# Cross-attention over 16 batches on one core: end batches' moves over several queues, a third early projection tile, and a new order of work in the head and the tail

### What does this kernel compute?

```
x, ctx: 16 batches of (256 channels, 512 positions), float32
layer 0:  g = g_w ctx + g_b;  theta = theta_w x + theta_b;  phi = phi_w ctx + phi_b   (128 channels)
          y = g (phi^T theta) / 512                         (no softmax)
          x1 = batchnorm(w_w y + w_b) + x
layer 1:  q = Wq x1 + bq;  k = Wk ctx + bk   (64 channels);  v = Wv ctx + bv   (256 channels)
          attn = softmax(q^T k) over the 512 keys, for each of 512 queries
          out = v attn^T + x1
```

### What was edited?

- Batches 0 and 14: the sixteen quadrant moves are issued by more than one engine: batch 0 eight by SyncE and eight by GpSimd, batch 14 six by SyncE, five by ScalarE, five by GpSimd. The loop's batches keep SyncE alone.
- Head: projection tile 0 of the next batch is made one slot earlier, in slots -1 and 0 (tiles 2 and 3 were already). VectorE instead of ScalarE takes the high part of the context of batch 2. SyncE loads that context before it spreads the keys of batch 0. The lists of slots 0 and 1 get a new order.
- Tail: in the last slot TensorE does the high-part products of batch 14 first and its low-part products after; VectorE takes one of the four low parts; the PSUM pairs of the last batch's halves are swapped; ScalarE saves batch 14's high parts among the exponentials, not after them.
- Loop: `product_mt` waits on a semaphore that counts phi and g alone; keys and queries are projected one behind the other; VectorE turns tile 2 ahead of the low part of theta; the cuts of `attend` move.

```diff
-        half_pv_ps = [[pv_ps[0], pv_ps[1]], [s_ps[2], s_ps[3]]]
+        half_pv_ps = [[s_ps[2], s_ps[3]], [pv_ps[0], pv_ps[1]]]
...
+        def quad_home(b, q, m):
+            return pt_raw[b.parity][m * BLOCK:(m + 1) * BLOCK, q]
+        def quad_turned(q, m):
+            return turned[q * BLOCK:(q + 1) * BLOCK, m].rearrange("p i j n -> p i (j n)")
+        def quads_of(b, queue):
+            quads = [(q, m) for q in range(QUADS) for m in range(QUADS)]
+            if is_slot(b, 0):
+                parts = {"sync": quads[:8], "gpsimd": quads[8:]}
+            elif is_slot(b, B - 2):
+                parts = {"sync": quads[:6], "scalar": quads[6:11], "gpsimd": quads[11:]}
+            else:
+                parts = {"sync": quads}
+            return parts.get(queue, [])
+        def wait_moved(eng, b):
+            whole = 16 * QUADS * QUADS
+            short = 16 * len(quads_of(b, "gpsimd")) if is_slot(b, B - 2) else 0
+            eng.wait_ge(pt_moved[b.parity], (b.pair() + 1) * whole - short)
+            if is_slot(b, 0) or is_slot(b, B - 2):
+                eng.wait_ge(pool_moved[0 if is_slot(b, 0) else 1], 16 * len(quads_of(b, "gpsimd")))
...
-                for q in range(QUADS):
-                    for m in range(QUADS):
-                        sp.dma_start(pt_raw[b.parity][m * BLOCK:(m + 1) * BLOCK, q],
-                                     turned[q * BLOCK:(q + 1) * BLOCK, m].rearrange("p i j n -> p i (j n)")
-                                     ).then_inc(pt_moved[b.parity], 16)
+                for q, m in quads_of(b, "sync"):
+                    sp.dma_start(quad_home(b, q, m), quad_turned(q, m)
+                                 ).then_inc(pt_moved[b.parity], 32 if is_slot(b, 0) else 16)
...
                 if is_slot(b, -1):
+                    load_ctx(b.plus(3))
                     spread_k(b.plus(1))
-                    load_ctx(b.plus(3))
                     load_x(b.plus(3))
                     spread_k(b.plus(2))
...
+            def move_quadrants(b):
+                pool.wait_ge(turned_done, count(b, NT, NT))
+                for q, m in quads_of(b, "gpsimd"):
+                    pool.dma_start(quad_home(b, q, m), quad_turned(q, m)).then_inc(pool_moved[0 if is_slot(b, 0) else 1], 16)
             def save_pt_low(d):
-                for i in range(NT):
+                for i in range(NT - 1 if is_slot(d, B - 2) else NT):
...
+                if is_slot(b, 0) or is_slot(b, B - 2):
+                    move_quadrants(b)
...
+            def move_quadrants(b):
+                act.wait_ge(turned_done, count(b, NT, NT))
+                for q, m in quads_of(b, "scalar"):
+                    act.dma_start(quad_home(b, q, m), quad_turned(q, m)).then_inc(pt_moved[b.parity], 16)
...
                 elif is_slot(b, 0):
-                    split_high(b.plus(2))
+                    save_v_high(a, 0)
                     exponential(b, 0)
                     exponential(b, 1)
-                    save_v_high(a, 0)
+                    save_v_high(a, 1)
+                    exponential(b, 2)
+                    save_theta_high(a)
+                    exponential(b, 3)
+                    save_mt(a)
+                    normalise(b, 2)
+                    save_v_high(a.plus(1), 2)
+                    save_t1_high(a)
+                    normalise(b, 3)
+                    save_v_high(a.plus(1), 3)
+                    split_x_high(b.plus(2))
+                    save_q(a)
+                    save_k(a.plus(1))
+                    save_v_high(a.plus(1), 0)
+                elif is_slot(b, 1):
+                    exponential(b, 0)
+                    exponential(b, 1)
                     save_v_high(a, 1)
                     exponential(b, 2)
                     exponential(b, 3)
                     save_theta_high(a)
+                    save_mt(a)
                     normalise(b, 2)
+                    save_t1_high(a)
                     normalise(b, 3)
-                    save_mt(a)
...
+                    for i in range(NT):
+                        save_pt_high(d, i)
                     split_high(b.plus(2))
                     split_x_high(b.plus(2))
                     save_q(a)
                     save_k(a.plus(1))
                 elif is_slot(b, B - 1):
+                    save_pt_high(d, 0)
+                    save_pt_high(d, 1)
                     exponential(b, 0)
+                    save_pt_high(d, 2)
                     exponential(b, 1)
-                    save_pt_high(d, 0)
+                    save_pt_high(d, 3)
                     exponential(b, 2)
                     exponential(b, 3)
-                    for i in range(1, NT):
-                        save_pt_high(d, i)
                     normalise(b, 2)
                     normalise(b, 3)
                     save_pt_high_half(b, 0)
...
@@ vector @@
+            def split_high(b):
+                dve.wait_ge(ctx_loaded[b.parity], (b.pair() + 1) * 16)
+                nc.vector.tensor_copy(ctx_h[b.parity][:], ctx_sb[b.parity][:]).then_inc(ctx_h_done, 1)
...
-                return nc.vector.tensor_tensor(phig[a.parity][:, j, :], pgv_bank(j)[:, 0:PG], bpg, ALU.add)
+                nc.vector.tensor_tensor(phig[a.parity][:, j, :], pgv_bank(j)[:, 0:PG], bpg, ALU.add).then_inc(phig_saved, 1)
...
+            def save_last_pt_low(d):
+                i = NT - 1
+                dve.wait_ge(pth_saved, count(d, NT, NT))
+                nc.vector.tensor_tensor(pt_l[d.parity][:, i, :].rearrange("p (q n) -> p q n", q=QUADS), raw_tile(d, i),
+                                        pt_h[d.parity][:, i, :].bitcast(F32).rearrange("p (q n) -> p q n", q=QUADS),
+                                        ALU.subtract).then_inc(ptl_last_saved, 1)
...
+                    split_high(a.plus(2))
                 elif is_slot(b, 0):
-                    for j in range(NT):
-                        row_max(b, j)
+                    row_max(b, 0)
+                    row_max(b, 1)
                     save_pgv(a, 0)
+                    row_max(b, 2)
+                    save_pgv(a, 1)
+                    row_max(b, 3)
                     row_inverse(b, 0)
-                    save_pgv(a, 1)
+                    save_theta_low(a)
+                    row_inverse(b, 1)
                     normalise(b, 0)
                     normalise(b, 1)
-                    row_inverse(b, 1)
-                    save_theta_low(a)
+                    save_t1_low(a)
                     turn(b, 0)
                     turn(b, 1)
-                    save_t1_low(a)
+                    for c in range(CK):
+                        save_x1(a, c)
                     turn(b, 2)
                     turn(b, 3)
                     save_pgv(a.plus(1), 2)
                     save_pgv(a.plus(1), 3)
-                    for c in range(CK):
-                        save_x1(a, c)
+                    save_pgv(a.plus(1), 0)
...
                 elif is_slot(b, B - 1):
                     for j in range(NT):
...
                     row_inverse(b, 0)
                     normalise(b, 0)
                     normalise(b, 1)
+                    save_last_pt_low(d)
                     row_inverse(b, 1)
+                    save_pt_low_half(b, 0)
                     save_out(d, 0)
-                    save_pt_low_half(b, 0)
+                    save_pt_low_half(b, 1)
                     save_out(d, 1)
-                    save_pt_low_half(b, 1)
                     for h in range(2):
                         for c in range(CK):
                             save_out_half(b, h, c)
...
                     save_pgv(a, 2)
                     turn(b, 1)
                     save_pgv(a, 3)
+                    turn(b, 2)
                     save_theta_low(a)
-                    turn(b, 2)
                     turn(b, 3)
                     save_t1_low(a)
                     save_out(d, 0)
...
@@ tensor @@
             def product_mt(a):
-                if is_at_most(a, 0):
-                    pe.wait_ge(first_phig_saved, 1)
+                if is_early(a):
+                    pe.wait_ge(pgv_saved, count(a, NT, NT))
                 else:
-                    pe.wait_ge(pgv_saved, count(a, NT, NT))
+                    pe.wait_ge(phig_saved, count(a, NT, NT))
...
+            def attend_step(d, c, i, n, first, last):
+                if first and is_slot(d, B - 2):
+                    pe.wait_ge(out_saved, count(d.plus(-1), CK, c + 1))
+                elif first:
+                    pe.wait_ge(pgv_saved, count(d.plus(2), NT, pgv_place(d.plus(2), 2 + c)))
+                if c == 0 and n == 0:
+                    pe.wait_ge(pth_saved, count(d, NT, i + 1))
+                if c == 0 and n == 2 and is_slot(d, B - 2) and i == NT - 1:
+                    pe.wait_ge(ptl_last_saved, 1)
+                elif c == 0 and n == 2:
+                    pe.wait_ge(ptl_saved, count(d, NT, i + 1))
```

(86 more changed lines are left out.)

### Where does the old version spend its time?

One profiled execution on the slowest core, in us unless ns is written; L12 is line 12 of the kernel. 1 busy time (PEld: TensorE's weight loads), 2 busy tenths in 40 slices (PEclk: granted clock), 3 DMA queues, 4 the chain that ended last, 5 costly groups with the idle time before them and its releaser, 6 DMA issues.

```text
span 323.2 us, 5711 instructions
## 1 busy us (share of the span) xinstructions
PE 305.1 (94%) x1811; PEld 219.2 (68%) x1811; DVE 219.1 (68%) x436; ACT 198.2 (61%) x457; POOL 150.5 (47%) x95
## 2 busy tenths in 40 slices
PE   8997759999999999999999999999999999999396
PEld 4766437776767777676767677676777767675186
DVE  4767774785849587585949678584958768595333
ACT  5578463774848566674857577484956668480621
POOL 0532227174653818265562817465381827550320
PEclk9999998999999999999999999999999999999789
DMA  7350355444656446473645646473645546433302
GB/s 268 122 166 16 74 136 153 120 166 104 185 142 187 133 110 210 101 231 93 203 115 140 190 102 219 106 227 95 181 138 141 179 103 219 106 106 81 116 32 97
DMA packets 28322, 45.34 MB, mean 140 GB/s; under 512 B 5904, under 2 KB 6672, under 8 KB 28304
## 3 DMA queue, kind: packets, MB, share of 16 engines
q1 hardware_dynamic: 28016, 45.05, 47.8%
q10 hardware_dynamic: 288, 0.07, 0.1%
HBM read 17.83 MB, written 8.39 MB: 81 GB/s over the span
## 4 chain that ended last, share of the span: by engine, by line
PE 65%; DVE 15%; SPq 6%; issue 5%; ACT 5%; DMA 3%; POOL 1%; DVEq 0%
PE pv_ps L972 24%; PE ring_ps L825 14%; PE pv_ps L825 6%; SPq L299 5%; PE ring_ps L903 5%; DVE negmax L630 5%; PE s_ps L944 4%; DVE phig L651 3%; DVE v_l L654 3%; PE ring_ps L839 3%; DVE turned L646 2%; PE s_ps L931 2%; PE ring_ps L912 2%; DMA pt_raw<-turned 1%; DMA ctx_sb<-ctx_dram 1%
## 5 line engine op out<-in xcount | busy, mean ns | idle before, releaser
L369 POOL TENSOR_TENSOR pt_l<-pt_raw,pt_h 128x512 fp32r<-128x512 f32 x60 | 76.6, 1290 | 119.8 <-ACT pt_h L453 118.4
L679 DVE SCALAR_TENSOR_TENSOR out_sb<-pv_ps,vec,x 128x512 f32<-128x512 f32 x30 | 22.5, 751 | 59.4 <-PE pv_ps L972 59.4
L972 PE MATMUL pv_ps<-pt_h,v_h 128*128 128x512 f32 x120 | 48.7, 406 | 7.7 <-ACT pt_h L453 7.7
L442 ACT ACTIVATE s_ps<-s_ps,negmax 128x512 f32<-128x512 f32 x60 | 40.0, 668 | 24.7 <-DVE negmax L630 24.7
L972 PE MATMUL pv_ps<-pt_h,v_l 128*128 128x512 f32 x120 | 53.8, 448 | 0.0
L972 PE MATMUL pv_ps<-pt_l,v_h 128*128 128x512 f32 x120 | 50.7, 422 | 0.8 <-POOL pt_l L369 0.6
L359 POOL TENSOR_TENSOR x_l<-x_sb,x_h 128x1024 fp32r<-128x1024 f32 x16 | 38.3, 2395 | 16.9 <-DVE x_h L580 10.7
L353 POOL TENSOR_TENSOR ctx_l<-ctx_sb,ctx_h 128x1024 fp32r<-128x1024 f32 x15 | 36.0, 2398 | 21.8 <-ACT ctx_h L414 21.8
L630 DVE TENSOR_REDUCE negmax<-s_ps 128x1 f32<-128x512 f32 x64 | 39.8, 684 | 8.9 <-PE s_ps L944 8.9
L453 ACT CAST pt_h<-pt_raw 128x512 fp32r<-128x512 f32 x60 | 37.3, 627 | 7.6 <-DMA pt_raw<-turned 7.6
L646 DVE STREAM_TRANSPOSE turned<-s_ps 128x512 f32<-128x512 f32 x60 | 40.2, 692 | 0.0
(11 more groups left out here) (124 smaller groups left out, 582.9 us busy)
## 6 DMA issues: line engine op xcount, KB each, us to landing
pt_raw<-turned SPq DMA_DIRECT2D x240, 64.0 KB, 2.0
x_sb<-x_dram SPq DMA_DIRECT2D x16, 512.0 KB, 4.7
ctx_sb<-ctx_dram SPq DMA_DIRECT2D x15, 512.0 KB, 3.9
out_dram<-out_sb SPq DMA_DIRECT2D x30, 256.0 KB, 2.3
k_rep<-k_rep SPq DMA_DIRECT2D x48, 64.0 KB, 2.0
ctx_sb<-ctx_dram SPq DMA_DIRECT2D x2, 256.0 KB, 3.2
pgv_raw<-w_pgv_dram SPq DMA_DIRECT2D x2, 256.0 KB, 3.6
out_dram<-out_sb SPq DMA_DIRECT2D x4, 128.0 KB, 1.7
```

The lines of the kernel that those rows point to most:

```text
L369: nc.gpsimd.tensor_tensor(pt_l[d.parity][:, i, :].rearrange("p (q n) -> p q n", q=QUADS), raw_tile(d, i), pt_h[d.parity][:, i, :].bitcast( ...
L442: nc.scalar.activation(softmax_home(b, j), s_ps[j][:], ACT.Exp, bias=negmax[:, j:j + 1], accum_out=rowsum[:, j:j + 1]).then_inc(exp_done, 1)
L679: nc.vector.scalar_tensor_tensor(out_sb[d.parity][:, c, :], pv_ps[c][:], vec[:, COL_BV + c:COL_BV + c + 1], x1[d.third][:, c, :], ALU.add, ...
L972: last = nc.tensor.matmul(pv_ps[c][:], v[third][:, i, c * P:(c + 1) * P], pt[p][:, i, :], start=(step == 0), stop=(step == 3 * NT - 1))
```

### How fast was the old version?

| | |
|---|---|
| median of 3 runs | 325.07 us (324.39 to 326.43) |
| profiled execution | 324.96 us, its span 323.2 us |
| TensorE (PE) busy | 305.1 us, 94% of the span |
| VectorE (DVE) busy | 219.1 us, 68% |
| ScalarE (ACT) busy | 198.2 us, 61% |
| GpSimd (POOL) busy | 150.5 us, 47% |
| quadrant moves `pt_raw<-turned` | 240 of 64.0 KB, median 2.0 us from issue to landing |

### What happened to the run time?

Faster: a run takes 5.8% less time than it did.

The changed kernel takes 305.94 us (median of 4 runs, 305.75 to 307.24) against 325.0 us before (4 runs, 324.39 to 326.43); the ratio is 0.9416, 95% interval 0.9375 to 0.9457. That is 19 us less, where 8.5 us less was forecast. The profiled execution takes 305.77 us, its span is 304.0 us (before 323.2 us).

A forecast was written before the change was run, and what follows sets the result against it. The prediction took TensorE to bound the middle, with gains only where it idles, in head and tail: 325.1 us less 4.9 us in the tail and 3.6 us in the head, loop zero, about 316.6 us, range 312.5 to 321.5.

The forecast's parts named there:

- The steady loop gets only reordered waits: zero: Middle of the kernel: TensorE hardly idles there and the same matmuls remain, so the change gains 0 us.
- Tail, forecast 4.9 us less: Tail: 4.4 us of wait and 1.5 us of low clock saved, 1 us given back, 4.9 us less.
- The wait behind the scores: Tail: of the 5.41 us that batch 14's first attention matmul waits for moves, 4.4 us goes.
- Low clock: Tail: 1.5 us saved from the low TensorE clock behind the wait for batch 14's moves.
- ScalarE's longer string: Tail: ScalarE's longer string before the last transposes gives 1 us back.
- High parts first: Tail: eight high-part pairs run before any low part, which hides GpSimd's subtractions; no separate size given.
- Head, forecast 3.6 us less: Head: 3.6 us less in all, of some 7 us idle between 24 and 48 us.
- the earlier landing of batch 0's moves: Head: GpSimd's eight moves stand behind its 2.38 us x_l subtraction, so the landing gains only 1 to 4 us.
- mt and t1, which the forecast rightly moved into idle time: Head: a projection tile of 1.4 us, with mt and t1, moves into idle time.
- GpSimd's issues: Tail: at 0.6 to 1.2 us each, GpSimd's five take 3 to 6 us; landing 4 to 6 us sooner.
- the forecast's strongest case for a slower kernel: Head and tail: GpSimd issues over 2 us each, head's landing 5 us later, tail gains nothing, 329 us; chance of slower 0.04.

### Why was the prediction wrong?

The kernel became 19 us faster (325.0 to 305.94 us, ratio 0.9416), forecast was 316.6 us with a range of 312.5 to 321.5. In the profiled executions the tail gave 8.2 us of it, the loop 7.9 and the head 3.1. The direction was right, the size missed by 10.7 us, and most of that is one step.

**"The steady loop gets only reordered waits: zero" failed, and it is the main cause of the miss.** The forecast said that TensorE hardly idles in the middle and has the same matmuls to do, so that nothing could be gained there. The loop's period fell from 18.43 to 17.78 us, 7.9 us over twelve batches. Two edits on TensorE do it. The product mt no longer waits for the low part of v: with that wait put back alone the kernel took 309.81 us, 3.9 us more. Keys and queries, both matmuls on 32-column tiles, now stand side by side instead of each between 128-column matmuls: with them parted again it took 310.82 us, 4.9 us more. Each entry into such a group cost about 0.09 us and each exit about 0.11 us beyond the normal 0.235 us from one start to the next, twice a period before and once now. By the trace that passage makes half of the 0.41 us gained a period; the other half is that the keys no longer come 0.09 us too early for x1, and that the two groups overlap by 0.13 us. The waits were short enough to vanish in the overlap of matmuls, so that busy time said 223.34 of 224 us. They stood in the trace before: TensorE's weight loads stood idle 5.6 us, in twelve times, ahead of mt until v's low part was saved, and 4.4 us, in twelve times, ahead of the queries. The Trainium skill, Perfetto Trace Analysis, Identifying the Most-Contended Engine, says that matmul busy time is no good measure of how close a kernel is to its limit, since the instructions are pipelined. This case agrees: a matmul drawn at 0.40 us is followed by the next after 0.235 us, so a short gap counts as busy. On the passage between tile shapes the Trainium skill, TensorEngine Tiling (Array Packing), Key Properties, says: "Changing tiling mode (not just tile) drains the TensorE". The trace agrees: ahead of the queries the weight loads stood idle 0.4 us and behind each group 0.2 us with no releaser, and the 0.09 and 0.11 us above go with them. Not all of the exit need be that, since behind mt, whose tiles have 128 columns throughout, the next start is 0.08 us late too (118.49 to 118.81 us in the changed kernel).

**VectorE's swapped turn was taken for nothing, and is part of the loop's gain.** With only the two edits of TensorE in the kernel before, the time was 318.59 us and four of twelve periods were too long by 0.2 to 1 us. The chain of waits ran there through the ring of turning, sixteen issues on SyncE, landing, high parts and softmax, and ScalarE waited 7.8 us for the moves. With VectorE's turn of tile 2 moved ahead of theta's low part as well, that wait was 2.5 us and the time 316.62 us, against 325.33 us for the kernel before in runs made alongside. So the loop's three edits make about 8 of the 19 us: 7.9 us in the periods of the changed kernel, and 7.7 us of periods or 8.7 us of median in the kernel before.

**Tail, forecast 4.9 us less, measured 8.2.** The mechanism was right: with batch 14's moves on SyncE's queue alone the kernel took 313.16 us, 7.2 us more. Three sizes were off. The wait behind the scores was put at 4.4 us, and attention starts 5.25 us sooner after the scores (6.56 to 1.31 us), as the last move lands 6.5 us after the first issue and not 11.5. Low clock was put at 1.5 us: TensorE's granted clock was 0.5, its lower level of 1.2 GHz, for some 6 us behind the idle 5.4 us, and twenty matmuls that take 5.31 us at full clock took 7.59 us behind such an idle time, 2.28 us. The Trainium skill, TensorE: Matmul & The Clock Gate, What's actually happening, says that "the default state is throttled, and activity releases the throttle"; here the clock was back at 1.0 once the matmuls had run on, and it never fell in the changed tail. And 1 us was taken off for ScalarE's longer string, which never came: in the chain of waits TensorE runs without a break from 287.5 us to 301.26 us, its last matmul. High parts first, which the forecast named without a price of its own, did hide the subtractions: with the old order of products the kernel took 308.14 us, 2.2 us more.

**Head, forecast 3.6 us less, measured 3.1 us:** the sum came near, but its parts were not all as forecast, so part of that is luck, and no run undid a head edit alone. The term that failed is the earlier landing of batch 0's moves, put at 1 to 4 us. The moves do come earlier (SyncE's last issue starts at 39.9 instead of 43.1 us), but ScalarE's softmax ran until 44.06 us and took their place, so that attention of batch 0 starts only 1.2 us sooner (44.73 against 45.91 us). Ahead of that the scores of batch 1 start 1.7 us sooner (35.79 against 37.50 us), which is more than the whole gain at that point. The other 1.9 us of the 3.1 come behind the start of attention, where mt and t1, which the forecast rightly moved into idle time, no longer stand among its matmuls. The low clock behind the head's wait stayed: granted 0.50 from 46 to 48 us, and from 48 to 50 us in the kernel before.

**GpSimd's issues** were put at 0.6 to 1.2 us each, and the forecast's strongest case for a slower kernel needed over 2 us. They took 0.50 us each, less than SyncE's 0.63 us from one to the next, also while VectorE was busy. The Trainium skill, DMA: Bandwidth & Descriptors, Specifications, gives this path the longer latency to the first byte; the times from issue to landing point the same way (2.2 against 2.0 us, median), but what counted here was the issue. The Trainium skill, DMA: Bandwidth & Descriptors, Issuing engines are not separate DMA queues, says that several issuing engines save only sequencer time, usually small beside the transfer: here the issues took 10.03 of the 11.5 us from the first issue to the last landing, so this case is not the usual one.

### What carries over to other kernels?

A TensorE that is busy 99.7% of a loop can still lose 3.5% of it: measure the distance from one start to the next around every matmul of another shape and every wait, and read the waits of the weight loads. Put small matmuls of one tile shape side by side, and let each wait count only what the product reads. When a loop gets shorter, look at once for the next ring of waits (here the one with sixteen issues of 0.63 us on one queue), and where one engine must wait for many small transfers at the end, spread their issue: the idle time costs twice, as wait and as low clock behind it.

### What did the runs show of the hardware?

- At a granted clock of 1.0 an f32 matmul of 512 columns is drawn at 0.40 us and the next starts 0.23 to 0.24 us behind it, so a gap below some 0.17 us doesn't show in the busy time.
- Behind an idle time of 5.4 us TensorE's granted clock was 0.50 for some 6 us of matmuls; twenty of them took 7.59 us behind an idle time of 5.97 us, and 5.31 us at a clock of 1.00.
- GpSimd issues a 64 KB move between SBUF partitions in 0.50 us (13 of them, 0.496 to 0.637), SyncE in 0.59 us plus 0.04 us, ScalarE in 0.62 us. With three queues at once, and a 256 KB store issued 0.7 us behind it, SyncE's last move landed after 3.44 us, on SyncE's queue alone after 2.06 us; which of the two lengthened it is not shown.
- SyncE's issue now and then takes far longer than 0.59 us: up to 1.84 us in the loop before, 1.78 us after, 1.91 us with TensorE's two edits alone and 1.68 us with the turn moved as well. Only in the third of these did TensorE's periods stretch to 18.7 us.
